# Reordering the prologue and the last retrieval of a test-time-memory attention and FP4 feed-forward kernel

**Trace summary.** How to read it: one execution, slowest core, us unless ns; L and a number is a source line. 1 busy time by engine, 2 the same in 40 slices (tenths; PEclk the granted TensorE clock), 3 DMA queues, 4 the chain that set the end, 5 groups by cost and what they waited for, 6 DMA issues and landing times.

```text
span 288.6 us, 5433 instructions; the slowest of 8 cores (286.0 to 288.6 us)
## 1 busy us (share of the span) xinstructions
PE 272.9 (95%) x2035; PEld 236.5 (82%) x2035; DVE 230.8 (80%) x518; ACT 127.8 (44%) x322; POOL 107.3 (37%) x135
## 2 busy tenths in 40 slices
PE   7979989999999999999999999999999998997993
PEld 6767969999989899887989898998889896774662
DVE  2367998797768784798979989798965979899985
ACT  4655454854583450635253343526344341525430
POOL 3550765155145020133534525174342526321112
PEclk9999999999999999999999999999999999999998
DMA  5999220000000000000000000000000000000002
GB/s 144 217 323 277 106 73 1 2 0 2 0 0 2 0 1 2 1 2 0 2 0 2 1 2 0 2 0 0 3 2 0 2 2 0 0 5 0 0 0 73
DMA packets 8249, 9.03 MB, mean 31 GB/s; under 512 B 1888, under 2 KB 6688, under 8 KB 8224
## 3 DMA queue, kind: packets, MB, share of 16 engines
q1 hardware_dynamic: 8224, 8.69, 10.4%
HBM read 8.17 MB, written 0.52 MB: 30 GB/s over the span
## 4 chain that ended last, share of the span: by engine, by line
PE 66%; DVE 21%; issue 5%; DMA 3%; SPq 2%; ACT 2%; POOL 1%; POOLq 0%; DVEq 0%; ACTq 0%
PE bank L1285 18%; PE bank L1348 9%; PE bank L1312 6%; PE bank L1324 4%; PE bank L1416 4%; PE bank L1318 4%; PE bank L1381 4%; PE bank L1369 4%; PE bank L1404 4%; PE bank L1432 3%; DMA W<-L_attn_w_kv 3%; PE bank L1390 2%; PE bank L1361 2%; DVE U L1041 2%; DVE mom L1028 1%
## 5 line engine op out<-in xcount | busy, mean ns | idle before, releaser
L434 POOL TENSOR_TENSOR W<-U,w 128x512 f32<-128x512 f32 x32 | 41.4, 1292 | 30.3 <-DVE U L1041 30.3
L1041 DVE SCALAR_TENSOR_TENSOR U<-U,gates,mom 128x256 f32<-128x256 f32 x64 | 31.4, 531 | 0.0
L1285 PE MATMUL bank<-wkv_high,cur_high 128*128 128x512 f32 x64 | 28.0, 437 | 0.9 <-DVE wkv_low L813 0.4
L1028 DVE SCALAR_TENSOR_TENSOR mom<-mom,gates,bank 128x256 f32<-128x256 f32 x64 | 27.6, 472 | 0.9 <-PE bank L1416 0.8
L1285 PE MATMUL bank<-wkv_low,cur_high 128*128 128x512 f32 x64 | 25.3, 395 | 0.0
L1285 PE MATMUL bank<-wkv_high,cur_low 128*128 128x512 f32 x64 | 25.3, 395 | 0.0
L416 POOL TENSOR_TENSOR vrs<-vss,neghalf 128x4 f32<-128x4 f32 x8 | 8.7, 1084 | 44.0 <-DVE vss L916 44.0
L400 POOL CAST cur_high<-yT 128x256 fp32r<-128x256 f32 x11 | 6.0, 544 | 42.6 <-PE bank L1285 28.3
L1432 PE MATMUL bank<-wgu,raw_gate 128*128 128x384 f32 (+1 forms) x64 | 20.7, 464 | 0.6 <-ACT raw_gate L601 0.6
L1061 DVE SCALAR_TENSOR_TENSOR dh<-dsl,bank 128x512 f32<-128x512 f32 x12 | 8.2, 686 | 13.3 <-PE bank L1324 13.3
L1318 PEld LDWEIGHTS bank<-w,turned 128*128 128x128 f32 x128 | 16.1, 191 | 1.6 <-ACT turned L690 0.3
(11 more groups left out here) (200 smaller groups left out, 717.4 us busy)
## 6 DMA issues: line engine op xcount, KB each, us to landing
W<-L_attn_w_kv SPq DMA_DIRECT2D x2, 512.0 KB, 8.9
mom<-L_attn_w_combine SPq DMA_DIRECT2D x1, 1024.0 KB, 13.4
wq<-L_attn_w_q SPq DMA_DIRECT2D x1, 1024.0 KB, 14.6
raw_down<-L_ffn_w_down SPq DMA_DIRECT2D x1, 704.0 KB, 10.4
raw_gate<-L_ffn_w_gate SPq DMA_DIRECT2D x1, 640.0 KB, 7.0
raw_up<-L_ffn_w_up SPq DMA_DIRECT2D x1, 640.0 KB, 6.7
W<-L_attn_w_kv SPq DMA_DIRECT2D x2, 256.0 KB, 3.7
wgu<-window SPq DMA_DIRECT2D x1, 512.0 KB, 6.6
```

Of the source, the lines that this page charges most:

```text
L434: nc.gpsimd.tensor_tensor(W_v[:, h:h + 2, c, :], u, w01[:, None, :].broadcast_to([P, 2, 2 * DH]), ALU.add).then_inc(pool_W, 1)
L1028: nc.vector.scalar_tensor_tensor(out=mom_v[:, h, :], in0=mom_v[:, h, :], scalar=gates_v[:, h, chunk:chunk + 1], in1=dW_bank[pair][c][:, e ...
L1041: nc.vector.scalar_tensor_tensor(out=u_new, in0=u_old, scalar=gates_v[:, H + h, chunk:chunk + 1], in1=mom_v[:, h, :], op0=ALU.mult, op1=AL ...
L1285: ins = mm(dst[:, :], cur_v[load % 2][x][:, k, :], w[y][:, k, c0:c0 + GW], start=(k == 0 and j == 0), stop=(stop and k == KD - 1 and j == ...
```

**Timings so far.**

| what | value |
|---|---|
| time, median of 3 runs | 291.81 us (290.36 to 328.31) |
| the profiled execution | 290.39 us, span 288.6 us on its slowest core |
| spans of the 8 cores | 286.0 to 288.6 us, granted clock 0.995 to 0.998 |
| busy TensorE / VectorE / ScalarE / GpSimd | 95% / 80% / 44% / 37% of the span |
| chain that ended last | TensorE 66%, VectorE 21%, issue 5%, DMA 3% |
| GpSimd power of the retrieval's norm (line 416) | 1084 ns each, 8 times |

**Reference program.**

```python
ss = _rmsnorm(seq, store_norm_g)            # x * rsqrt(mean(x*x) + 1e-6) * g
lr = sigmoid(ss @ w_step) * MAX_LR          # per token and head
mom_gate, decay = sigmoid(chunk_mean(ss) @ w_mom), sigmoid(chunk_mean(ss) @ w_decay)
keys, values = split(ss @ w_kv)
grads = vmap(grad(chunk_loss))(mem_ws, keys, lr, values)   # two-layer memory MLP, one gradient per 64-token chunk
momentum = _assoc_scan(mom_gate, -grads)
updates = _assoc_scan(1.0 - decay, momentum)
q = _rmsnorm(seq, retrieve_norm_g) @ w_q
vals = silu(q @ (mem_w0 + updates[0])) @ (mem_w1 + updates[1])
vals = _rmsnorm(vals) * (mh_gamma + 1.0) * gate
x = _layernorm(x + vals @ w_combine)
gate, y = fp4_linear(x, w_gate), fp4_linear(x, w_up)
x = _layernorm(x + fp4_linear(silu(gate) * y, w_down))
```

**Modification.** In the prologue the first token tile goes ahead of the key weights in the DMA queue. The epsilon of the norm becomes a column of the tokens, squared with them, so that GpSimd no longer adds it. TensorE turns tile 0 into columns before it turns the keys, projects the keys of step 0 before the hidden weights, and projects the keys of step 1 and transposes the activation of step 0 ahead of the first values. VectorE and ScalarE are reordered to match; the last token group is normed after the step scale, and GpSimd scales the small weights after it loads tile 1. In the three retrieving steps that also quantise tokens (the last step among them) VectorE norms the retrieved values between the momentum and the U of the first pair. In the last step one feed-forward half product moves from behind the combining to ahead of it.

```diff
--- before.py
+++ after.py
@@ -165,9 +165,10 @@
         qw_max, qw_inv, qw_scale = (sb(n, NQ) for n in ("qw_max", "qw_inv", "qw_scale"))
 
 
-        xw = wgu_all[:, 0:XT * D].rearrange("p (t d) -> p t d", t=XT)
+        xw_eps = wgu_all[:, 0:XT * (D + 1)].rearrange("p (t d) -> p t d", t=XT)
+        xw = xw_eps[:, :, 0:D]
         SQUARES = 4
-        squares = wd_all[:, 0:SQUARES * D].rearrange("p (t d) -> p t d", t=SQUARES)
+        squares = wd_all[:, 0:SQUARES * (D + 1)].rearrange("p (t d) -> p t d", t=SQUARES)
         wkT_v = U[:, 0:KD * DI].rearrange("p (k h n) -> p k h n", k=KD, h=H)
         keys_raw, values_raw = ([w.rearrange("p (k n) -> p k n", k=KD) for w in pair] for pair in (
             (W[:, 0:KD * GW], x1[:, 0:KD * GW]), (W[:, 2 * KD * GW:3 * KD * GW], W[:, 3 * KD * GW:4 * KD * GW])))
@@ -234,7 +235,7 @@
             sem("act_" + n) for n in ("q", "a1T", "a1", "th", "k", "dpT", "ax", "sq", "vT", "mid"))
         dve_dp, dve_dh1, dve_t, dve_ss, dve_vn, dve_vlow, dve_res, dve_m, dve_u, dve_mid, dve_mv = (
             sem("dve_" + n) for n in ("dp", "dh1", "t", "ss", "vn", "vlow", "res", "m", "u", "mid", "mv"))
-        pool_cur, pool_kw, pool_aw, pool_W, pool_s, pool_ln, eps_added = (sem("pool_" + n) for n in ("cur", "kw", "aw", "W", "s", "ln", "eps"))
+        pool_cur, pool_kw, pool_aw, pool_W, pool_s, pool_ln = (sem("pool_" + n) for n in ("cur", "kw", "aw", "W", "s", "ln"))
         dve_ve = sem("dve_ve")
 
         fw_q, turn_pe, turn_act = sem("fw_q"), sem("turn_pe"), sem("turn_act")
@@ -250,7 +251,7 @@
         TO_BLOCKS = QOPS - 3
         LN_OPS = 2
         HOPS = QOPS - 2
-        CONSTS = 9
+        CONSTS = 10
 
         def tile_rows(t):
             return P if t < T else YB - S
@@ -323,10 +324,11 @@
                 sp.dma_start(values_raw[hg],
                              in_rows[:, :, DI + hg * GW:DI + (hg + 1) * GW]).then_inc(v_in[hg], 16)
 
-            for k in range(KD):
+            window_in(0, 0, 1)
+            sp.dma_start(keys_raw[0][:, 0, :], in_rows[:, 0, 0:GW]).then_inc(k_in[0], 16)
+            sp.dma_start(sg[:, :], store_g).then_inc(sg_in, 16)
+            for k in range(1, KD):
                 sp.dma_start(keys_raw[0][:, k, :], in_rows[:, k, 0:GW]).then_inc(k_in[k], 16)
-            sp.dma_start(sg[:, :], store_g).then_inc(sg_in, 16)
-            window_in(0, 0, 1)
             sp.dma_start(w01[:, 0:DH], mem_w0).then_inc(w0_in, 16)
             window_in(1, 1, PRE)
             sp.dma_start(rg[:, :], retrieve_g).then_inc(small_in, 16)
@@ -363,32 +365,23 @@
             nc.gpsimd.affine_select(out=ident[:, :], in_=ident[:, :], compare_op=ALU.not_equal, fill=1.0, base=0,
                                     pattern=[[-1, P]], channel_multiplier=1).then_inc(ident_set, 1)
             pool.wait_ge(ident_set, 1)
-            consts = ((neghalf[:, :], -0.5), (ssq[:, T:XT], 1.0), (ones, 1.0), (raw_gate[LASTM:P, (MT - 1) * D:MT * D], 0.0),
+            consts = ((neghalf[:, :], -0.5), (xw_eps[:, :, D:D + 1], (RMS_EPS * D) ** 0.5), (ssq[:, T:XT], 1.0), (ones, 1.0), (raw_gate[LASTM:P, (MT - 1) * D:MT * D], 0.0),
                       (raw_up[LASTM:P, (MT - 1) * D:MT * D], 0.0), (carry_v[:, :, CH - 1:CH], 1.0), (weight_u_v[:, :, CH - 1:CH], 1.0),
                       (vsq_v[:, :, DH:DH + 1], RMS_EPS))
             assert CONSTS == 1 + len(consts)
             for k, (part, value) in enumerate(consts):
                 nc.gpsimd.memset(part, value).then_inc(const_set, 1)
                 pool.wait_ge(const_set, k + 2)
+            def token_scale(g):
+
+                t0, t1 = XGROUPS[g]
+                pool.wait_ge(sq_done, t1)
+                nc.gpsimd.tensor_tensor(rstd[:, t0:t1], ssq[:, t0:t1], neghalf[:, t0:t1], ALU.pow).then_inc(rstd_done, 1)
+
+            token_scale(0)
             pool.wait_ge(sg_in, 16)
             nc.gpsimd.tensor_scalar(minus_sg[:, :], sg[:, :], -1.0, None, ALU.mult).then_inc(sg_set, 1)
-
-            def token_scale(g):
-
-                t0, t1 = XGROUPS[g]
-                pool.wait_ge(sq_done, t1)
-                nc.gpsimd.tensor_scalar(ssq[:, t0:t1], ssq[:, t0:t1], RMS_EPS, None, ALU.add).then_inc(eps_added, 1)
-                pool.wait_ge(eps_added, g + 1)
-                nc.gpsimd.tensor_tensor(rstd[:, t0:t1], ssq[:, t0:t1], neghalf[:, t0:t1], ALU.pow).then_inc(rstd_done, 1)
-
-            token_scale(0)
             token_scale(1)
-
-            pool.wait_ge(small_in, 16 * 5)
-            for kind, gain, sign in ((0, sg, 1.0), (1, sg, -1.0), (2, sg, 1.0), (3, rg, 1.0)):
-                for k in range(KD):
-                    nc.gpsimd.tensor_scalar(wl_v[:, k, kind, :], wsm_v[:, k, kind, :], gain[:, k:k + 1], sign,
-                                            ALU.mult, ALU.mult).then_inc(wl_set, 1)
 
             def load_cur(load):
 
@@ -435,6 +428,11 @@
                                             w01[:, None, :].broadcast_to([P, 2, 2 * DH]), ALU.add).then_inc(pool_W, 1)
 
             load_cur(1)
+            pool.wait_ge(small_in, 16 * 5)
+            for kind, gain, sign in ((0, sg, 1.0), (1, sg, -1.0), (2, sg, 1.0), (3, rg, 1.0)):
+                for k in range(KD):
+                    nc.gpsimd.tensor_scalar(wl_v[:, k, kind, :], wsm_v[:, k, kind, :], gain[:, k:k + 1], sign,
+                                            ALU.mult, ALU.mult).then_inc(wl_set, 1)
             token_scale(2)
             for n in range(N0):
                 if n + 2 <= N0:
@@ -501,7 +499,7 @@
                     rows = tile_rows(t)
                     if t >= SQUARES:
                         act.wait_ge(sq_done, t - SQUARES + 1)
-                    nc.scalar.activation(squares[0:rows, t % SQUARES, :], xw[0:rows, t, :], ACT.Square, scale=D ** -0.5,
+                    nc.scalar.activation(squares[0:rows, t % SQUARES, :], xw_eps[0:rows, t, :], ACT.Square, scale=D ** -0.5,
                                          accum_out=ssq[0:rows, t:t + 1]).then_inc(sq_done, 1)
 
             def columns(t0, t1):
@@ -526,17 +524,13 @@
                 nc.scalar.activation(wkm_v[0][:, k, hg * GW:(hg + 1) * GW], prep_bank[hg][k][:, :], ACT.Copy,
                                      scale=sg[:, k:k + 1]).then_inc(wkm_high, 1)
 
-            turned_keys(0, 0)
-            turned_keys(0, 1)
             token_squares(0)
-            act.wait_ge(sg_in, 16)
-            hidden_weights(0, 0)
             first_columns()
-            hidden_weights(0, 1)
-            token_squares(1)
-
+            for k in range(KD):
+                turned_keys(0, k)
             act.wait_ge(cur_low, 1)
             columns(*XGROUPS[0])
+            token_squares(1)
 
             def rates_before():
 
@@ -648,24 +642,32 @@
                 cols = FF_HALVES[s][1] - FF_HALVES[s][0]
                 nc.scalar.activation(gsig[j % 2][s][:, 0:cols], gate_bank[s][:, 0:cols], ACT.Silu).then_inc(f_sig[s], 1)
 
+            def hidden_columns(n):
+                act.wait_ge(pe_a1T, n + 1)
+                nc.scalar.activation(turned[:, :], b_T[:, :], ACT.Copy).then_inc(act_a1T, 1)
+
+            keys(0)
+            act.wait_ge(sg_in, 16)
+            for k in range(KD):
+                hidden_weights(0, k)
+            columns(*XGROUPS[1])
             silu(0)
-            keys(0)
             one_more(0)
-            columns(*XGROUPS[1])
             token_squares(2)
+            hidden_columns(0)
             rates_before()
             turned_w1()
+            gates_before()
             for n in range(N0):
-                act.wait_ge(pe_a1T, n + 1)
-                nc.scalar.activation(turned[:, :], b_T[:, :], ACT.Copy).then_inc(act_a1T, 1)
-                if n == 0:
-                    gates_before()
-                    columns(*XGROUPS[2])
+                if n > 0:
+                    hidden_columns(n)
                 if n == N0 - 1:
                     square_weights(n - 1)
                 if n + 1 == EARLY:
                     act.wait_ge(weights_set, 6)
                 keys(n + 1)
+                if n == 0:
+                    columns(*XGROUPS[2])
                 silu(n + 1)
                 if n == 0:
                     for k in range(KD):
@@ -868,28 +870,29 @@
 
 
             dve.wait_ge(sg_in, 16)
-            for k in range(KD):
-                dve.wait_ge(k_in[k], 16)
-                keys_high(0, k)
-            for k in range(KD):
-                keys_low(0, k)
+            dve.wait_ge(k_in[0], 16)
+            keys_high(0, 0)
             normalise(0, *XGROUPS[0])
+            keys_low(0, 0)
             first_columns_low()
+            dve.wait_ge(k_in[1], 16)
+            keys_high(0, 1)
+            keys_low(0, 1)
+            normalise(1, *XGROUPS[1])
             for k in range(KD):
                 hidden_weights_low(0, k)
             dve.wait_ge(sg_set, 1)
             dve.wait_ge(v_in[0], 16)
             for k in range(KD):
                 values_high(0, k)
-            normalise(1, *XGROUPS[1])
             for k in range(KD):
```

(130 more changed lines are left out.)

**After the run.** Change in run time: +0.56%.

The changed kernel takes 292.32 us (median of 20 runs) against 290.06 us before (20 runs, measured with it). The ratio of the mean times (291.9 and 290.3 us) is 1.0056, 95% interval 1.0031 to 1.0081: about 1.6 us slower. The profiled execution took 292.7 us, its slowest core (core 3) 290.9 us.

The account below looks back on a forecast made before the run. TensorE was taken to bound the span, the value weights' landing the prologue. From about 291.0 us, 2.0 us won in the prologue and 0.4 us in the norming and last steps gave 288.6 us, range 286.5 to 291.0.

Parts of the forecast that it names:

- The prologue's term: Prologue: TensorE work moved into the wait ahead of the values, and norming moved away, win 1.7 to 2.6 us, say 2.0.
- its way to the other side: Prologue: the slower outcome, reordered lists chaining so the values start 2 us late; with the last step's stall, 293.0 us.
- The last step's term: Three norming steps and the last one: moved norm and half product, filling TensorE's 0.78 us wait, together give 0.4 us.
- the stall: Last step: VectorE may wait 0.4 us for GpSimd's scale in the moved norm's new slot, delaying U.
- the reordered lists could chain on each other: Prologue: tiles 1 to 3, hidden weights, then hidden projection chain, so the values start 2 us late.

**Why the prediction was wrong.**

The forecast was 288.6 us, 2.4 us faster; the change made the kernel 1.6 us slower (ratio 1.0056). Two causes of about equal size make that up. The retrieval's new order, put alone into the kernel before, gave a ratio of 1.0023 (1.0006 to 1.0040): it delays the last step by 0.82 us on every core. The new prologue alone gave 1.0025 (1.0003 to 1.0048): it shortens the median core by 0.2 us but lengthens the slowest core by 0.74 us in the mean, and the time is that of the slowest core. Below, the first dp is VectorE's first output gradient, which ends the prologue; the key half is the first of the two transfers of the key weights; U is the second of VectorE's two scans.

**The prologue's term, 2.0 us won, had the path wrong.** The prediction took the landing of the value weights as the bound in the new order too, and reckoned that the key projection and the transposes, 1.9 us of TensorE, would move into the wait ahead of the values, and that the norming of tiles 1 to 3 would leave VectorE's way. In the kernel before, that landing was the bound: on seven of eight cores the first dp came 10.1 to 10.2 us after it. In the new order it no longer was: there the first dp came 9.2 to 13.3 us after it.

- The work moved forward has a chain of its own. The hidden weights now come behind tile 0 and its keys on TensorE, and behind the norming of tiles 1 to 3 on VectorE, which waits 2.8 us in the median core for GpSimd's scale. So their low half starts at 12.8 us instead of 10.1, and the first hidden projection at 14.26 instead of 11.78. The second keys, the transposes and the values follow it on TensorE without a pause: on all eight cores the values start 3.25 to 3.27 us behind it, so there was no wait ahead of them left to fill. In the profile of the whole change they start 0.94 us later than before (17.52 against 16.58 in the median core), and TensorE's first product for the memory's prediction only 0.59 us earlier (21.64 against 22.23), not 2. The prediction named this chain, but only as its way to the other side.
- The size of the wait was read from one core, the slowest of the profile. There the value weights had landed late and held VectorE until 14.72 us; over the eight cores the median of that start was 13.28 us. That core's first dp started at 24.83 us, the median core's at 23.50. So 1.3 us of the lateness belonged to that core alone.
- The norming of the third token group was put behind the step scale. It starts at 22.11 us instead of 20.26 and now ends last ahead of the first dp. The step scale itself takes 0.74 us instead of 0.17, beside a subtraction of GpSimd that takes 0.73.

So the first dp gains 0.08 us in the median core, where 1.7 to 2.6 were expected. With the new prologue alone, in another execution, it gained 0.93 us, still under the range. Part of that difference is TensorE's: on core 7 the four identity transposes behind tile 0 took 0.93 us in the first and 0.60 us in the other, both at a granted clock of 1.00, and the first hidden projection came 8.58 and 7.93 us after the start of tile 0's norm. What sets this was not tried.

**No term stood for the cores' scatter.** In the old order the start of VectorE's list scattered by 1.7 us too (4.78 to 6.49), but on seven of eight cores the first dp followed the values' landing, and the core that started latest, 1.2 us behind the median, had its first dp only 0.7 us behind it. In the new one a core whose first key half lands late carries it to the end: with the prologue alone, one core started 2.4 us behind the median and ended 2.4 us behind it. With the whole change the key half landed after 6 us on three of eight cores, before on none, and the worst of these cores also ran at a lower clock after an idle wait of 2.54 us: from its first tile's norm to its first dp it needed 18.8 us, the two other late cores 17.1 and 17.2. Issuing the first key half ahead of the token tile again, with all else as changed, gave a ratio of 1.0031 (1.0006 to 1.0056) instead of 1.0056 (1.0031 to 1.0081), and 5 of 96 cores above 289.5 us instead of 26 of 152. This points to the key half's place, but the intervals overlap, and a late key half isn't all that makes a core long: of the three above 289.5 us in the profile of the whole change, two took 1.9 to 2.0 us longer than the other cores from their last U to the end, at a granted clock of 0.81 from 271.5 us on, and one of these two had its key half at 4.6 us. The store gain in the first place of the queue did nothing for the scatter (292.78 us). Why a key half lands late on some cores and not on others stays open: it did so in second place, in third, and in first place when the token tile followed it.

**The last step's term had the wrong sign.** The prediction saw the stall: 0.4 us of VectorE waiting for GpSimd's scale; 0.29 was measured. It still booked 0.4 us of gain, since TensorE's wait of 0.78 us before the combining was to be filled. Two steps failed. First, U. Moving the norm from behind U to ahead of it leaves only the momentum between the first pair of U and the second, so that the second pair starts while GpSimd adds the first to W, and takes 1.32 us instead of 0.87. All eight cores of the changed kernel's trace show how: a U that starts with 0.30 us or more of such an addition left ends 277 to 288 ns after the addition's end (96 of 96, three more on each core than before), one that starts with under 0.08 us left, or with no addition beside it, takes about 476 ns, and the momentum, which reads a PSUM bank, takes 470 ns beside an addition and 474 without. This agrees with the Trainium skill, "SBUF — State Buffer", section "Who interferes with whom": a VectorE instruction with two SBUF inputs contends with a GpSimd instruction that reads SBUF, and the order of issue decides which of them blocks. The three norming steps all have such a pair; in the first two of them the delay is hidden (their step times fell by 0.08 and 0.14 us), in the last it is not.

Second, what TensorE wins there isn't on the path. From the last U it goes over GpSimd's last addition to the last retrieval, and from there to the end it takes 40.6 us in the median core with and without the change. That start moved from 17.40 to 18.22 us after the last dp, just the 0.82 us of VectorE, while TensorE waited 0.47 us for the momentum. With the norm alone put back it moved to 17.87 us: the half product too costs something in its new place, because the last addition then took 1.92 instead of 1.51 us, beside two VectorE products that took 0.95 instead of 2.02.

What the prediction had right is that the transfer order doesn't bring the values earlier, that the norm's new slot would stall, and that the reordered lists could chain on each other (its 293.0 us for that case, 291.0 plus 2, leaves out the stall that it names with it). The clock's drop in the prologue it didn't foresee.

**What to carry to other kernels.**

Before pricing what could fill a wait, check that the wait is still there in the new order: here the work placed ahead of it had a wait of its own. Read a wait on the median core and not only on the slowest one, whose wait may be its own late transfer; and a chain without slack turns the scatter of landings into the time of the slowest core. Before an instruction is moved between two VectorE instructions, see what it kept apart: here it was the 0.7 us that held an SBUF-only U clear of GpSimd's addition. A filled TensorE wait was worth nothing here, where VectorE and GpSimd set the step's end.

**What the runs showed of the hardware.**

- The same last addition of GpSimd and the same two VectorE products took 1.51 and 2.02 us in one kernel, 1.92 and 0.95 us in another, though their recorded starts lay alike to 0.01 us: which engine pays for such a meeting can't be read from the starts.
- The same 256 KB transfer, issued at 1.16 us on every core, landed between 4.3 and 7.4 us in one execution, and the small transfer issued after it landed 0.2 to 0.8 us behind it.
- In two of the eight cores of the changed kernel's profile the granted clock stood at 0.81 from 271.5 us on. One of them (core 0) ended at 289.7 us where another with the same last U (core 7, 245.39 against 245.38 us) ended at 287.8. No other traced core showed this, and what brought it on was not tried.
